# Stream and experts in one program block, with three experts' first rows taken during the last routing, and x1 summed transposed

## What was changed

The two program blocks become one, so that an engine may go from the stream to the experts without all engines meeting; the tiles of the experts share PSUM with those of the stream and their SBUF lies over tiles of the stream, which is why loads wait for counts of finished chunks. The groups are now 4, 2, 4 and 4. For experts 0 to 2 a table of pages is made before the last 500 tokens are placed: their groups 0 and 1 take row blocks, in pairs, that tokens of the last block cannot reach, and these six groups are computed between the steps that finish the last block. The other two groups of these experts, and all of experts 3 to 7, follow when the last rows are placed. Only the ends of three regions are filled before the first of those loads, each for two row blocks.

In the stream, x is loaded a second time in transposed form (`x_t`, 500 tokens by 128, 250 KB a block) and added to the relu before the turn. One product with [identity | gate] turns x1 and yields the gate's sums at once; the gate columns have their mean taken out, and the sums are scaled by the reciprocal standard deviation afterwards. The turn of the normed x1, its copy and the separate gate product go away. The steps of finishing a block are placed at other chunks, with places of their own in the last block.

```diff
 CP = ROWS * BLOCKS
-GROUPS = [4, 4, 3, 3]
-GFIRST = [0, 4, 8, 11]
+GROUPS = [4, 2, 4, 4]
+GFIRST = [0, 4, 6, 10]
 G = len(GROUPS)
+PAIR = 2
+PAIRS = BLOCKS // PAIR
+TOUCHED = 4
+SOON = 3
+SEQ = ([(e, g) for e in range(SOON) for g in (0, 1)] + [(e, g) for e in range(SOON) for g in (2, 3)]
+       + [(e, g) for e in range(SOON, E) for g in range(G)])
+AT = {eg: s for s, eg in enumerate(SEQ)}
+S = len(SEQ)
 LEAD = 2
 NS = 2
 DOWN_LAG = 2
-STORE_LAG = 3
+FINISH_LAG = 3
+YT = 4
...
-                    if c == 20 and u >= 1:
+                    if c == 0 and u >= 1:
+                        load_xt(u - 1)
+                    if c == 30 and u == NB - 1:
+                        load_xt(u)
+                        for e in range(SOON):
+                            load_w(e)
+                    if c == 23 and u >= 1:
                         store_x1(u - 1)
                     if type(u) is int and u == 1 and c == 12:
                         sp.wait_ge(fill_set, 2)
                         sp.dma_start(rows_at(EMPTY, max(GROUPS)), fill).then_inc(empty_set, 16)
+            def load_xt(v):
+                if v >= 1:
+                    sp.wait_ge(x1t_ready, v)
+                sp.dma_start(xt[:], x_t[v]).then_inc(xt_full, 16)
...
+            def load_w(e):
+                i = e % WR
+                if e >= WR:
+                    sp.wait_ge(wlo_ready, e - WR + 1)
+                    sp.wait_ge(down_made, AT[e - WR, G - 1] + 1)
+                elif e >= 1:
+                    sp.wait_ge(chunk_done, ALL - CHUNKS + W_PAST)
+                sp.dma_start(w1r[i][:], w1[e]).then_inc(w1_full[i], 16)
+                sp.dma_start(w2r[i][:], w2[e].rearrange("(f p) d -> p f d", p=P)).then_inc(w2_full[i], 16)
+            def load_page(e, g, b, n):
+                page = sp.value_load(page_i[0:1, e, b:b + 1], min_val=0, max_val=EMPTY)
+                sp.dma_start(nat[e % NATS][:, b:b + n, :], rows_at(page, n)).then_inc(nat_full[e % NATS][g], 16)
...
             blocks(sp, body)
-            sp.dma_start(w1r_0[:], w1[0]).then_inc(w_first, 16)
-            sp.dma_start(w2r_0[:], w2[0].rearrange("(f p) d -> p f d", p=P)).then_inc(w_first, 16)
+            sp.wait_ge(empty_set, 16)
+            sp.wait_ge(pages_early, 1)
+            for i in range(2):
+                sp.wait_ge(scattered[i], 16 * TJ * (NB // 2 - i))
+            for e in range(SOON):
+                sp.wait_ge(chunk_done, ALL - CHUNKS + NAT_PAST[e] if e < len(NAT_PAST) else ALL)
+                load_pairs(e, (0, 1))
             store_x1(NB - 1)
-            fill_tails()
-            sp.wait_ge(empty_set, 16)
-            sp.wait_ge(w_first, 32)
+            store_y(0)
+            wait_alone(sp, tail_ready, 1)
+            for e in range(SOON):
+                fill_tail(e, tails_soon)
+            store_y(1)
+            sp.wait_ge(pages_ready, 1)
+            sp.wait_ge(tails_soon, 16 * SOON)
+            sp.wait_ge(scattered[1], 16 * TJ * NB // 2)
+            for e in range(SOON):
+                load_pairs(e, (2, 3))
+                store_y(2 + e)
...
-            def copy_xn2t(v):
-                act.wait_ge(xn2_turned, v + 1)
-                if not (type(v) is int and v == 0):
-                    act.wait_ge(logits_made, v)
-                nc.scalar.activation(xn2t[:], ps_x2[:], ACT.Copy).then_inc(xn2t_ready, 1)
+                nc.scalar.activation(xn1t[:], ps_x1, ACT.Copy).then_inc(xn1t_ready, 1)
+            def copy_x1(v, par):
+                act.wait_ge(x1_turned, v + 1)
+                if v >= 2:
+                    act.wait_ge(scattered[par], v // 2 * (16 * TJ))
+                    act.wait_ge(x1_stored[par], v // 2 * 32)
+                for i in range(2):
+                    last = nc.scalar.activation(pay[par][:, 2 * i:2 * i + 2, 0:D], ps_r[i][:, :, 0:D], ACT.Copy)
+                last.then_inc(x1_ready, 1)
...
+            v = NB - 1
+            for e in range(SOON):
+                w_high(e)
+            x_high(0)
+            relu(v, 1)
+            relu_up(0, [0, 1])
+            x_high(1)
+            copy_x1(v, 1)
+            relu_up(0, [2])
+            x_high(2)
+            relu_up(0, [3])
+            std_2(v)
+            x_high(3)
+            relu_up(1)
+            exp_(v)
+            x_high(4)
+            relu_up(2)
...
+            def gate_turn():
+                nc.vector.tensor_copy(turn[:, 0:D], ident)
+                dve.wait_ge(gate_summed, 1)
+                nc.vector.scalar_tensor_tensor(out=turn[:, D:TURN], in0=ps_x1[:, 0:E], scalar=-1.0 / D, in1=wgt[:, GATEW:GATEW + E],
+                                               op0=ALU.mult, op1=ALU.add).then_inc(gate_set, 1)
...
-            def add_x1(v, par):
-                dve.wait_ge(relu_turned, v + 1)
-                if v >= 2:
-                    dve.wait_ge(scattered[par], v // 2 * (16 * TJ))
-                    dve.wait_ge(x1_stored[par], v // 2 * 32)
-                nc.vector.tensor_tensor(pay[par][:, :, 0:D], ps_r[:], xin[par][:], ALU.add).then_inc(x1_ready, 1)
+            def add_x1t(v):
+                dve.wait_ge(relu_ready, v + 1)
+                dve.wait_ge(xt_full, (v + 1) * 16)
+                nc.vector.tensor_tensor(rt[:], rt[:], xt[:], ALU.add).then_inc(x1t_ready, 1)
...
             def gate_shift(v):
                 steps[0] = 0
-                dve.wait_ge(logits_made, v + 1)
                 gateb = wgt[0:TP, GATEB:GATEB + TJ * E].rearrange("p (j e) -> p j e", e=E)
-                step(v, nc.vector.tensor_tensor(logit[:], ps_l[:, 0:TJ * E].rearrange("p (j e) -> p j e", e=E), gateb, ALU.add))
+                for i in range(2):
+                    two = slice(2 * i, 2 * i + 2)
+                    last = nc.vector.tensor_tensor(logit[:, two, :], ps_r[i][:, :, D:TURN],
+                                                   rstd2[:, two].unsqueeze(2).to_broadcast([TP, TJ // 2, E]), ALU.mult)
+                step(v, last)
+                step(v, nc.vector.tensor_tensor(logit[:], logit[:], gateb, ALU.add))
...
+            def first_pairs():
+                tstep(1, nc.vector.tensor_tensor(full[:], counts(0, SOON, PAIRS), table(PEND, SOON, PAIRS), ALU.is_ge))
+                tstep(2, nc.vector.reduce_sum(first[:], full[:], AX))
+                tstep(3, nc.vector.tensor_tensor(pair[:], table(TURNED, SOON, BLOCKS), first[:].unsqueeze(2).to_broadcast([1, SOON, BLOCKS]),
+                                                 ALU.add))
+            def wrap_pairs():
+                for k in (4, 6):
+                    tstep(k, nc.vector.tensor_scalar(wrap[:], pair[:], float(PAIRS), float(PAIRS), ALU.is_ge, ALU.mult))
+                    tstep(k + 1, nc.vector.tensor_tensor(pair[:], pair[:], wrap[:], ALU.subtract))
+            def soon_pages(blocks, ready):
+                nc.vector.scalar_tensor_tensor(out=own[:, :, blocks], in0=pair[:, :, blocks], scalar=rows_of_pair,
+                                               in1=table(HALF, SOON, BLOCKS)[:, :, blocks], op0=ALU.mult, op1=ALU.add)
+                k = TABLE_STEPS if blocks.start == 0 else TABLE_STEPS + 1
+                tstep(k, nc.vector.scalar_tensor_tensor(out=unused[:, 0:SOON, blocks], in0=pair[:, :, blocks], scalar=rows_of_pair,
+                                                        in1=counts(0, SOON, blocks.stop - blocks.start), op0=ALU.mult, op1=ALU.is_ge))
+                nc.vector.scalar_tensor_tensor(out=page_i[:, 0:SOON, blocks], in0=unused[:, 0:SOON, blocks], scalar=float(EMPTY),
+                                               in1=own[:, :, blocks], op0=ALU.mult, op1=ALU.max).then_inc(ready, 1)
...
+            STEADY = dict(add_x1t=6, stats_2=15, norm_2=18, norm_1=21, gate=24, softmax=27, choose=28, count_rows=29,
+                          place=35, address=36, slots=37)
+            FINAL = dict(add_x1t=6, stats_2=13, norm_2=16, norm_1=24, gate=18, softmax=21, choose=21, count_rows=22,
+                         place=27, address=28, slots=29)
...
+                        if c == 30:
+                            first_pairs()
+                        if c == 31:
+                            wrap_pairs()
+                        if c == 32:
+                            soon_pages(slice(0, GFIRST[2]), pages_early)
                 lower_rest(u)
             h_low(0)
...
+            v = NB - 1
+            w_low(0)
+            w_low(1)
+            x_low(0)
+            add_x1t(v)
+            w_low(2)
+            x_low(1)
+            stats_2(v)
+            x_low(2)
+            split_h(0)
+            x_low(3)
+            rstd_2(v)
+            gate_shift(v)
+            norm_2(v)
+            softmax(v)
+            choose(v)
+            count_rows(v)
+            split_h(1)
+            x_low(4)
+            place(v)
+            address(v)
+            slots_of(v)
+            soon_pages(slice(GFIRST[2], BLOCKS), tabled)
             page_table()
+            split_h(2)
+            x_low(5)
+            result(0)
+            split_h(3)
```

(180 more changed lines are left out.)

692 lines of the change are left out of this document (295 added, 397 removed).

## The computation

```python
# LN: layernorm over the 128 features, no scale
h = item_feat @ W_item.T + b_item                    # 10000 x 128
x1 = x + relu(adj @ h + LN(x) @ W_user.T + b_user)   # adj is 10000 x 10000 f32

z = LN(x1)
probs = softmax(z @ gate_w + gate_b)                 # 8 experts
idx = argmax(probs); prb = probs[idx]
pos = (rank of the token among those of its expert, in token order)
kept = pos < 1563
y = relu(z @ w1[idx] + b1[idx]) @ w2[idx] + b2[idx]  # 128 -> 512 -> 128
out = x1 + nan_to_num(y * prb * kept)
```

## Baseline

| | |
|---|---|
| time, median of 3 runs | 1406.17 us (1404.67 to 1406.56) |
| profiled execution | 1406.22 us |
| its span in the profile | 1404.4 us |
| TensorE busy (matmul) | 1342.2 us, 96% |
| VectorE busy | 1204.0 us, 86% |
| ScalarE busy | 1016.6 us, 72% |
| GpSimd busy | 246.8 us, 18% |
| mean granted TensorE clock | 0.981 of full speed |
| HBM | 429.28 MB read, 32.45 MB written |

### Its profile

One profiled execution on the slowest core, in us unless ns is written; L12 is line 12 of the kernel. 1 busy time (PEld: TensorE's weight loads), 2 busy tenths in 40 slices (PEclk: granted clock), 3 DMA queues, 4 the chain that ended last, 5 costly groups with the idle time before them and its releaser, 6 DMA issues. The chain is left out here.

```text
span 1404.4 us, 19316 instructions
## 1 busy us (share of the span) xinstructions
PE 1342.2 (96%) x6308; PEld 1102.2 (78%) x6308; DVE 1204.0 (86%) x2126; ACT 1016.6 (72%) x1241; POOL 246.8 (18%) x198
## 2 busy tenths in 40 slices
PE   7999999999999999999999999999999995399995
PEld 5778888888888888888888888888888884288884
DVE  6779999999999999999999999999999995166563
ACT  4667777778787777787877787878787883266662
POOL 0000101101101011011010110101101102056666
PEclk9999999999999999999999999999999997699998
DMA  8999999999999999999999999999999993865641
GB/s 288 291 316 389 371 369 381 366 378 383 361 388 367 366 388 362 384 376 363 378 372 363 376 367 382 372 364 373 371 365 380 365 382 91 195 167 149 176 137 37
DMA packets 174944, 458.16 MB, mean 326 GB/s; under 512 B 26789, under 2 KB 68057, under 8 KB 174844
## 3 DMA queue, kind: packets, MB, share of 16 engines
q1 hardware_dynamic: 161020, 445.06, 87.6%
q0 software_dynamic: 13824, 11.88, 2.9%
HBM read 429.28 MB, written 32.45 MB: 329 GB/s over the span
## 5 line engine op out<-in xcount | busy, mean ns | idle before, releaser
L377 DVE TENSOR_TENSOR a_lo<-raw,a_hi 128x1000 fp32r<-128x1000 f32 x780 | 899.8, 1195 | 48.8 <-ACT a_hi L259 42.0
L259 ACT ACTIVATE a_hi<-raw 128x1000 fp32r<-128x1000 f32 x780 | 795.5, 1037 | 174.0 <-PE acc L596 168.7
L594 PE MATMUL acc<-a_hi,h_hi 128*128 128x500 f32 x1560 | 624.8, 400 | 0.4 <-DVE a_lo L377 0.2
L595 PE MATMUL acc<-a_lo,h_hi 128*128 128x500 f32 x1560 | 607.7, 390 | 0.0
L596 PE MATMUL acc<-a_hi,h_lo 128*128 128x500 f32 x1560 | 606.7, 389 | 0.0
L594 PEld LDWEIGHTS acc<-a_hi,h_hi 128*128 128x128 f32 x1560 | 293.7, 188 | 61.4 <-issue 4.8
L596 PEld LDWEIGHTS acc<-a_hi,h_lo 128*128 128x128 f32 x1560 | 293.8, 188 | 59.7
L595 PEld LDWEIGHTS acc<-a_lo,h_hi 128*128 128x128 f32 x1560 | 293.8, 188 | 59.2 <-issue 4.4
L678 POOL DMA_INDIRECT slots<-pay,slot_i x80 | 130.6, 1632 | 966.5 <-DVE slot_i L501 892.6
L1038 POOL DMA_INDIRECT out<-nat x112 | 114.9, 1026 | 90.1 <-issue 70.5
L900 DVE TENSOR_TENSOR xl<-ps_x,xh 128x448 fp32r<-128x448 f32 (+1 forms) x32 | 18.1, 566 | 69.2 <-ACT xh L843 69.2
(11 more groups left out here) (115 smaller groups left out, 898.1 us busy)
## 6 DMA issues: line engine op xcount, KB each, us to landing
raw<-adj_main SPq DMA_DIRECT2D x780, 500.0 KB, 5.8
nat<-slots SPq DMA_DIRECT2D x16, 451.5 KB, 5.1
nat<-slots SPq DMA_DIRECT2D x16, 338.6 KB, 6.0
early<-item_t SPq DMA_DIRECT2D x39, 128.0 KB, 3.2
xin<-x_in SPq DMA_DIRECT2D x20, 224.0 KB
out<-pay SPq DMA_DIRECT2D x20, 224.0 KB
slots<-early SPq DMA_DIRECT2D x9, 451.5 KB, 5.5
y_all<-yt SPq DMA_DIRECT2D x16, 224.0 KB
```

What stands on the lines that cost most here:

```text
L259: nc.scalar.activation(a_hi[n % SPLIT][:], raw[n % RAW][:], ACT.Copy).then_inc(hi_ready, 1)
L377: nc.vector.tensor_tensor(a_lo[n % SPLIT][:], raw[n % RAW][:], a_hi[n % SPLIT][:].bitcast(f32), ALU.subtract).then_inc(lo_ready, 1)
L594: nc.tensor.matmul(acc[par][:], wh, hi, start=(t == 0), stop=False)
L595: nc.tensor.matmul(acc[par][:], wh, lo, start=False, stop=False)
```

## Expected

The prediction took TensorE's instructions to bound the stream and a 44.2 us gap to follow it; 33 + 10 - 4 - 3 = 36 us gained gave 1370 us, with a range of 1354 to 1388 us.

## On the chip

Change in run time: -1.2%.

| | before | after |
|---|---|---|
| time, median | 1406.37 us (1404.67 to 1406.90) | 1388.87 us (1386.83 to 1391.84) |
| ratio, 95% interval | | 0.9877 (0.9865 to 0.9889) |
| profiled execution / its span | 1406.22 / 1404.4 us | 1386.83 / 1384.9 us |

The account below looks back on a forecast made before the run.

Parts of the forecast that it names:

- the overlap: Gap between the stream's last product and the experts: 18 row blocks moved into it, 27.8 us of TensorE's work.
- routing would be slowed by sharing engines: Gap after the stream: routing becomes slower as ScalarE and VectorE share it with the early groups; no separate size.
- The gap still shrank: Gap after the stream: its end near 1214 instead of 1219 us, 5 us more gained, an estimate.
- These two terms: Gap after the stream: 27.8 us of row blocks moved in and 5 us from its earlier end, together 33 us.
- The first step that failed: Stream: TensorE's smaller products save 1.0 us a block, half counted, 10 us gained over 19 blocks.
- The second: End of the last block: queue waits for finished chunks before loading weights, delaying matrix chunks, 4 us lost.
- The third: Experts: groups of two row blocks leave less work behind each weight load, 3 us lost.
- The strongest way to end slower: Stream bound by DMA or VectorE's new order: 2.5 us more a block, about 1430 us; chance of slower 0.06.
- VectorE might hold the stream: Stream: VectorE's new order as one possible bound, in the case where every block grows by 2.5 us.

## Review

### Why the forecast had the direction right and twice the size

The gain is the overlap, as forecast. Three experts' first 18 row blocks run while the last tokens are routed; with these groups alone held back until after the routing the kernel took 1408.66 us, so the overlap is worth 19.8 us, more than the whole 17.5. The forecast gave 27.8 us for it, 18 row blocks at 1.54 us, and the trace shows all 18 done inside the gap between the stream's last product and the remaining groups. That routing would be slowed by sharing engines was said too, without a price of its own; it costs 9.2 us (a gap of 37.2 us with the groups in it, 28.0 without). The gap still shrank by 7.0 us, for 5 forecast, because the new chain of routing, with three fills instead of eight, is 16.2 us shorter when nothing shares its engines, of which the sharing takes 9.2 back. These two terms together were 32.8 in the sum and come to 34.8, with the row blocks at the forecast's price: this half was right. What failed is all outside the gap.

The first step that failed is the stream. The forecast took TensorE's smaller products as the saving, counted half of 1.0 us a block, and got 10 us. The block shrank by 0.28 us only (56.52 to 56.25), and 19 blocks gave 4.2. The saving on TensorE is real, but the forecast took TensorE's instructions as what bounds a block because TensorE is busy for all of it, and counted no wait for VectorE, which works 53.9 of the 56.5 us. Once TensorE is faster it waits for VectorE's low parts of the matrix, 12.9 us in 780 us where the trace before shows none. With four small operations a block taken from VectorE these waits fell to 0.2 us, the block to 55.79 and the time by 9.8 us; so TensorE had 0.73 us a block to give, and 0.46 of it was lost to waits for VectorE. The added load of x in transposed form is the weaker rival: it makes ScalarE wait 62.1 us for chunks, 1.8 before, but with x loaded once, and 27.4 us of such waits, the block was 56.13 us and the time at most 2 to 3 us lower.

The second is the last block, +4 forecast, +7.5 measured. Its mechanism was named rightly: the matrix queue waits for finished chunks before it may load weights, 6.2 us with eight chunks unissued behind it, and ScalarE then stands 7.41 us and TensorE 4.61 us. The size, for which the forecast gave no working, was off: TensorE stands 5.5 us of the block in all, and products behind the long wait ran at a lower clock, seven of them in 0.62 us instead of 0.39. But to mend the wait alone wins nothing: with the weights behind the chunks the block shrank by 5.3 us and the kernel did not get faster (1391.12 us), because TensorE then waited 4.42 us for the early groups' rows. These can be loaded only when GpSimd's last indirect write has landed, 8.6 us after its start there and 8.2 with the change as it was. With the last steps of routing two chunks earlier besides, that write kept GpSimd for 8.94 us beside eight of VectorE's splits without a gap, and the kernel took 1388.15 us; only with small operations between these splits too, the write at 1.23 us, did the time fall clearly, to 1383.06 us.

The third is the experts behind the gap, +3 forecast, +8.8 measured, and its reason was wrong. Groups of two row blocks do not cost it: a later expert with the new groups takes 21.2 us, 21.1 before. In the 36.6 us behind the gap TensorE stands 5.9 us. These waits are in the first four lines of this timeline of the changed kernel (its last three are GpSimd's writes, for the end of the kernel); they are for rows split too late, for rows still on their way and for low parts of weights:

```profile
1220.23 0.44 PE L1079 MATMUL items<-xh,w1h 128*128 128x448 f32 x1 [1.32 <-issue]
1224.90 0.57 PE L1063 MATMUL users<-cst,nat 112*128 112x112 f32 x4 [1.58 <-DVE xl L872]
1240.10 0.60 PE L1063 MATMUL users<-cst,nat 112*128 112x112 f32 x4 [0.65 <-DMA nat<-slots]
1251.98 0.47 PE L1079 MATMUL items<-xh,w1h 128*128 128x448 f32 x1 [2.31 <-DVE w2l L867]
...
1340.16 0.94 POOL L1190 DMA_INDIRECT out<-nat  x1 [2.92 <-DVE nat L892]
...
1371.95 0.94 POOL L1190 DMA_INDIRECT out<-nat  x1 [0.30 <-issue]
...
1380.67 0.94 POOL L1190 DMA_INDIRECT out<-nat  x1 [0.30 <-issue]
```

Before, the first three experts ran with TensorE busy throughout. With the early groups held back until after the routing, these experts still took 67.25 us, from their first up product to that of the fourth, for 59.23 before, and three of the four waits stood at the same groups (1.31, 1.58 and 2.31 us). So the order, early groups first and the others behind, carries about 8 us of loss of its own, whatever the routing does. Of the 2.9 us beyond those waits the clock accounts for some 1.7 (an estimate, 3.6 x 0.47): behind the longest wait the granted clock was 0.53 from 1253.3 to 1256.9 us, and up products took 0.57 us instead of 0.36. The rest was not traced to a line.

The fourth was not in the sum: 3.2 us more at the end. GpSimd writes the output's row blocks one by one, 0.94 + 0.30 us each, and eight of them, the last two lines above among them, come behind the last result (1371.95 to 1380.67, the last started); before there were six, with the last result at 1394.1 and the last write at 1400.35. From 1340.16 us on GpSimd writes without a break (from 1370.64 before), so that in the last 41 us its writes set the end, not TensorE. That the backlog is longer because results now come in larger lumps, eight row blocks at once at 1349.6, was read from the trace and not tried.

The sum of the forecast's error on the spans is thus 5.8 us in the stream, 3.5 in the last block, 5.8 in the experts and 3.2 at the end, less 2.0 won in the gap: 16.3 us, and with rounding the 36 - 19.5 = 16.5 that are missing. The strongest way to end slower, a stream that grows by 2.5 us a block, did not come; that VectorE might hold the stream was the right suspicion at a fifth of the size (0.46 us a block).

### What to carry to other kernels

Work moved into a hole is worth its length less what it slows in the chain that made the hole: price that chain a second time with its engines shared, and look at what refills the pipeline behind it. A saving on the busiest engine counts only down to the next one, so subtract the second engine's busy time, with its usual idle, before counting it. A queue that serves a stream should not stand in front of a condition for something else; but mending one wait can uncover another, so look at what else has to be there by the earlier moment.

### What the runs showed of the hardware

An indirect write of 125 rows keeps GpSimd for 1.19 us alone and for up to 2.1 us beside VectorE's splits in the stream (subtractions of 1000 float32 columns, each with two inputs in SBUF). In two runs one write took 6.73 and 8.94 us, beside six and eight splits without a gap, and ended 1.1 us after they did (1171.65 for 1170.58, 1170.20 for 1169.14). That VectorE runs without a gap does not do it alone: in the kernel before, 17 writes lie beside six splits in a row and end 4.5 us before these do. One of them:

```profile
950.77 6.73 DVE L377 TENSOR_TENSOR a_lo<-raw,a_hi 128x1000 fp32r<-128x1000 f32 x6
950.95 2.06 POOL L678 DMA_INDIRECT slots<-pay,slot_i  x1 [0.30 <-issue]
```

With operations of 0.2 us between the splits the last write took 1.23 us in place of 8.94. What decides between 2 and 9 us stays open. In the run of eight, the share of the DMA engines was 0.00 from 1168 to 1170 us, so that they are not what held the write to 1170.20 (busy time by stretch with the last block's places computed earlier; the last three columns are the granted clock, the DMA share and GB/s):

```profile
1168.00:1170.00 2.00, 2.00 (x10) 1.67 (x9) 1.94 (x4) 1.91 (x5) 2.00 (x1) 1.00 0.00 0
```

The Trainium skill, page "SBUF — State Buffer", section "SBUF: two separate sides", states that VectorE and GpSimd share a port pair as an exclusive lock, taken for a whole instruction, which a VectorE instruction with two inputs in SBUF holds only against a GpSimd instruction that reads SBUF. The trace agrees in part: 8.94 us beside a run of 8.96 would fit a write that is locked out, 2.06 us beside a run of 6.73 would not fit one locked out for all of it. No run here showed the port itself.

TensorE's granted clock was 0.55 on the mean of 1164.40 to 1168.00 us, near the lower of its two levels (1.2 of 2.4 GHz), behind its wait of 4.61 us, and seven products of 500 columns took 0.62 us instead of 0.39 (busy time by stretch, after):

```profile
1164.40:1168.00 3.60, 3.60 (x10) 2.87 (x11) 3.43 (x9) 2.46 (x3) 0.00 (x0) 0.55 1.07 379
```

In the kernel with the loads moved and the gaps put in, where that wait is gone, the granted clock is 1.00 over 1150 to 1173.6 us. The price of a wait there is not its length alone: the nine products that start from 1164.70 on, these seven among them, take 3.59 us, up to the next start at 1168.29, instead of 9 x 0.226 = 2.03, and so add 1.6 us to it.
